# First tile's loads shared by two queues, and a first product in two halves

### What does this kernel compute?

```python
xt = jnp.transpose(x, (0, 2, 1))             # inputs.reshape(-1, F, D): had is D x F
had = jnp.einsum('bhd,bmd->bhmd', xt, xt)    # here B = 2048, F = 32, D = 64
had = had.reshape(B, F, D, D)
iu, ju = jnp.triu_indices(D, k=1)
V = had[:, :, iu, ju]
return V.reshape(B, -1)
```

### What was edited?

Each of the first tile's four loads is issued twice: SP loads samples 0 to 63 and ACT samples 64 to 127, and a product waits for both (the semaphore counts to 32). The first product, 4 fields by 4 rows by 32 columns (512 numbers per sample), becomes two of 2 fields each (256 numbers), each a piece with a store of its own. The pieces that release the second tile's loads are counted one higher.

```diff
--- before.py
+++ after.py
@@ -19,10 +19,11 @@
 
 
 LOADS = ((0, 0, 4), (0, 4, 8), (0, 8, 16), (0, 16, 32), (1, 0, 8), (1, 8, 16), (1, 16, 24), (1, 24, 32))
-SP_LOADS = (0, 2)
-ACT_FIRST_LOADS = (1, 3)
-
-ACT_LATER_LOADS = ((1, 4), (2, 5), (3, 6), (4, 7))
+
+SHARED_LOADS = (0, 1, 2, 3)
+SHARES = 2
+
+ACT_LATER_LOADS = ((2, 4), (3, 5), (4, 6), (5, 7))
 
 
 
@@ -52,7 +53,7 @@
 
 
 
-FIRST_ROWS = [square(0, 4, 0, 4), square(0, 4, 4, 8), square(4, 4, 0, 8),
+FIRST_ROWS = [square(0, 2, 0, 4), square(2, 2, 0, 4), square(0, 4, 4, 8), square(4, 4, 0, 8),
               ("triangle0", 0, 8, 0, 16, 8, 1, 0, 16), ("triangle1", 0, 8, 0, 16, 8, 1, 0, 16),
               ("triangle0", 0, 8, 0, 8, 8, 1, 0, 8), ("triangle1", 0, 8, 0, 8, 8, 1, 0, 8)]
 BANDS = [square(f, 4, j, j + 8) for j in (8, 16, 24) for f in (0, 4)]
@@ -64,7 +65,7 @@
 
 
 UNITS = [
-    (0, FIRST_ROWS, (1, 1, 1, 1, 1, 2)),
+    (0, FIRST_ROWS, (1, 1, 1, 1, 1, 1, 2)),
     (0, BANDS, (1, 1, 1, 1, 1, 1)),
     (0, squares(8, 4, 8), (1, 1, 1, 1, 2, 2)),
     (0, squares(16, 8, 8), (1, 1, 1, 1)),
@@ -134,14 +135,15 @@
         piece_stored = [ctx.enter_context(nc.semaphore(f"piece_stored{b}")) for b in range(BUFFERS)]
         slot_stored = [ctx.enter_context(nc.semaphore(f"slot_stored{s}")) for s in range(IN_FLIGHT)]
 
-        def load(engine, n):
+        def load(engine, n, p0=0, p1=P):
             t, j0, j1 = LOADS[n]
-            rows = bass.AP(x_dram.tensor, (t * X + j0 * ROW) * P, [[(j1 - j0) * ROW, P], [1, (j1 - j0) * ROW]])
-            engine.dma_start(x[:, t * X + j0 * ROW:t * X + j1 * ROW], rows).then_inc(rows_loaded[n], 16)
+            width = (j1 - j0) * ROW
+            rows = bass.AP(x_dram.tensor, (t * X + j0 * ROW) * P + p0 * width, [[width, p1 - p0], [1, width]])
+            engine.dma_start(x[p0:p1, t * X + j0 * ROW:t * X + j1 * ROW], rows).then_inc(rows_loaded[n], 16)
 
         def act_program(act):
-            for n in ACT_FIRST_LOADS:
-                load(act, n)
+            for n in SHARED_LOADS:
+                load(act, n, P // SHARES, P)
             for pieces, n in ACT_LATER_LOADS:
 
                 act.wait_ge(piece_computed, pieces)
@@ -175,14 +177,14 @@
                         _, f, fields, j, _, count, dj, _, _ = ops[n]
                         for m, (loaded_tile, j0, j1) in enumerate(LOADS):
                             if loaded_tile == t and m not in seen and (f + fields > j0 or j + (count - 1) * dj >= j0):
-                                dve.wait_ge(rows_loaded[m], 16)
+                                dve.wait_ge(rows_loaded[m], 16 * SHARES if m in SHARED_LOADS else 16)
                                 seen.add(m)
                         last = multiply(u, n)
                     last.then_inc(piece_computed, 1)
 
         def sp_program(sp):
-            for n in SP_LOADS:
-                load(sp, n)
+            for n in SHARED_LOADS:
+                load(sp, n, 0, P // SHARES)
             computed = paced = 0
             for u in range(PACED_FROM):
                 for c0, c1, _ in early_pieces(u):
```

### What did one profiled run look like?

One profiled execution on the slowest core, in us unless ns is written; L12 is line 12 of the kernel. 1 busy time (PEld: TensorE's weight loads), 2 busy tenths in 40 slices (PEclk: granted clock), 3 DMA queues, 4 the chain that ended last, 5 costly groups with the idle time before them and its releaser, 6 DMA issues.

```text
span 197.8 us, 231 instructions; the slowest of 8 cores (196.5 to 197.8 us)
## 1 busy us (share of the span) xinstructions
DVE 145.0 (73%) x127; POOL 0.2 (0%) x4
## 2 busy tenths in 40 slices
DVE  2999999999999999999999999999694000000000
POOL 0000000000000000000000000000000000000000
DMA  6999999999999999999999999999999999999996
GB/s 95 318 398 378 348 350 359 348 353 358 361 358 356 354 335 356 346 347 358 357 352 358 343 356 351 344 353 345 356 354 355 342 369 348 350 359 351 334 367 263
DMA packets 9650, 68.18 MB, mean 345 GB/s; under 512 B 1072, under 2 KB 1328, under 8 KB 4656
## 3 DMA queue, kind: packets, MB, share of 16 engines
q1 hardware_dynamic: 8784, 66.46, 95.9%
q10 hardware_dynamic: 864, 1.70, 2.8%
HBM read 2.10 MB, written 66.06 MB: 344 GB/s over the span
## 4 chain that ended last, share of the span: by engine, by line
DMA 42%; DVE 33%; issue 0%; SPq 0%; DVEq 0%
DMA unit_dram<-products 41%; DVE products L161 33%; DMA x<-x_dram 1%; SPq L201 0%; SPq L200 0%; DVEq L171 0%
## 5 line engine op out<-in xcount | busy, mean ns | idle before, releaser
L161 DVE TENSOR_TENSOR products<-x 128x256 f32<-128x256 f32 (+4 forms) x127 | 145.0, 1224 | 5.5 <-DMA x<-x_dram 3.6
L243 POOL MEMSET const-uint8-127<- 128x1 uint8 x1 | 0.1, 102 | 0.0
L243 POOL MEMSET const-bfloat16-1.0<- 128x1 bf16 x1 | 0.1, 101 | 0.0
L243 POOL MEMSET const-float32-0.0<- 128x1 f32 x1 | 0.1, 98 | 0.2 <-issue 0.2
L243 POOL MEMSET const-float32-1.0<- 128x1 f32 x1 | 0.1, 98 | 0.0
## 6 DMA issues: line engine op xcount, KB each, us to landing
unit_dram<-products SPq DMA_DIRECT2D x10, 1312.0 KB, 7.7
unit_dram<-products SPq DMA_DIRECT2D x9, 1344.0 KB, 7.6
unit_dram<-products SPq DMA_DIRECT2D x8, 1376.0 KB, 8.1
unit_dram<-products SPq DMA_DIRECT2D x14, 512.0 KB, 9.8
unit_dram<-products SPq DMA_DIRECT2D x6, 1024.0 KB, 15.1
unit_dram<-products SPq DMA_DIRECT2D x2, 2048.0 KB, 19.4
unit_dram<-products SPq DMA_DIRECT2D x4, 992.0 KB, 5.5
unit_dram<-products SPq DMA_DIRECT2D x1, 3200.0 KB, 22.2
```

Source lines behind the costliest of these rows:

```text
L161: return nc.vector.tensor_tensor(out, in0, in1, MULT)
L243: nc = bacc.Bacc("TRN2", target_bir_lowering=False, num_devices=CORES)
```

### What were the times without the change?

| what | value |
|---|---|
| time, median of 3 runs | 199.4 us (199.16 to 199.7) |
| time of the profiled execution | 199.18 us |
| its span, slowest core (core 1) | 197.8 us |
| spans of the 8 cores | 196.5 to 197.8 us |
| VectorE (DVE) busy | 145.0 us (73%), 127 instructions |
| DMA queue of SP (q1) | 66.46 MB, 95.9% of 16 engines' span |
| DMA queue of ACT (q10) | 1.70 MB, 2.8% |

### What did the forecast say?

It took the first load's wait and, from 7.2 us, the full DMA engines as the bounds; the first store about 0.5 us earlier, 0.3 to 0.4 us of it gained: 199.4 - 0.35, about 199.05 us, range 198.4 to 199.7 us.

### Did it help?

The edit cost 0.54% of the run time.

The time went from 199.49 us (median of 5) to 200.45 us (median of 5, 199.88 to 201.06): a ratio of 1.0054, with a 95% interval of 1.0033 to 1.0075. By this ratio the change costs about 1.07 us; the two medians differ by 0.96 us. The forecast was 199.05 us, between 198.4 and 199.7.

A forecast was written before the change was run, and what follows sets the result against it.

The forecast's parts named there:

- The end is set by when the DMA engines become full and by the bytes: Whole kernel: the sixteen DMA engines are full from 7.2 us on, at 396 and later 352 GB/s; VectorE only keeps ahead.
- Load 0 lands 0.2 to 0.3 us earlier: Kernel start: load 0 no longer shares the engines with load 1, saving a tenth of its 2.87 us.
- the first store comes about 0.5 us earlier: Kernel start: earlier landing of load 0 (0.2 to 0.3 us) together with the halved first product (0.27 us).
- A product of 256 columns: VectorE's halved first product: estimated 417 ns, from 684 ns for 512 columns; first store issued 0.27 us earlier than 4.35 us.
- Of the 0.5 us, 0.3 to 0.4 us are gained: End time: the part of the first store's 0.5 us lead expected to reach the end, called doubtful; 0.35 us taken.
- the hole before 4.4 us: Stretch before 4.4 us with the DMA engines at 31 GB/s, where an earlier store would count fully.
- The strongest way to the other side: SP queue: load 3's half (256 KB) delays the first store 0.7 us; with slower small packets, near 200.0 us; slower by over 0.3%: 0.14.

### Why was the prediction wrong?

**The main cause.** Sharing each of the four loads makes four issues on each queue out of two, and an issue for 64 samples takes 563 to 636 ns on SP (one on each of six cores 716 to 843 ns) where one for 128 samples took 371 to 421 ns. So loads 2 and 3, three quarters of the tile's bytes, are asked for between 1.9 and 2.9 us instead of at 1.16 us. From 2 to 4 us the cores moved 157 GB/s on average instead of 251 GB/s, and by 60 us a core was 0.436 MB behind, 1.24 us at 352 GB/s, beside a mean span 1.32 us longer. From 60 us on the DMA engines move about the same with either kernel (354 and 352 GB/s on core 1), so what is missing by then is not made up. With the loads left whole and only the second pair issued 0.9 us later, the kernel took 199.75 us against 199.18 us (1.0033, 1.0018 to 1.0048), and by 4 us about as many bytes were missing (0.227 MB, in the change 0.210 MB). That delay alone is about 0.66 of the 1.07 us (0.36 to 0.96 us), and 0.19 of the 0.436 MB missing by 60 us: the largest cause that a run isolates, about half of the loss.

The number of issues matters more than their length. With each load shared by columns, every issue was for 128 samples again and took about 0.42 us, loads 2 and 3 were asked for at 1.64 and 2.1 us, and the kernel still lost 0.50% (0.34 to 0.65%).

Point by point:

- *The end is set by when the DMA engines become full and by the bytes.* This held late in the kernel: from 60 to 141 us core 1 moved 354 GB/s after and 352 GB/s before. Early on, a full share does not settle the bytes: from 7.2 to 16 us the share was 1.04 in both kernels, and the cores moved 362 GB/s on average after the change and 402 GB/s before.
- *Load 0 lands 0.2 to 0.3 us earlier, the first store comes about 0.5 us earlier.* This held and was too small: over the cores VectorE's first product started at 3.24 us on average instead of 3.60 us, and the first store was issued at 3.69 us instead of 4.32 us. A product of 256 columns, estimated at 417 ns, took 419 and 424 ns on core 1.
- *Of the 0.5 us, 0.3 to 0.4 us are gained, because an earlier store in the hole before 4.4 us counts fully.* This is the step that failed. With the first product halved and the loads as before, the first store came 0.24 us earlier on average and nothing was gained (0.15% lost, 0.01 to 0.30%). The hole of 31 GB/s was read on core 1, and only four of the eight cores had one (5 to 72 GB/s; the others 218 to 305 GB/s from 3.6 to 4.4 us). Nor was it short of stores: loads 2 and 3 had been asked for and had not landed, and the change asked for them later. An early store of 128 KB starts the stores, but 0.21 MB of loads were missing by then. The forecast counted issues as free; the profile had their length (371 to 421 ns) and their place in the queue, and four in a row were simple to add up. The Trainium skill, in "DMA: Bandwidth & Descriptors", section "Issuing engines are not separate DMA queues", says that DMAs started by different engines run on the same 16 DMA engines, and that issuing from several saves only the sequencer's issue time. This case agrees and goes one step further: as both queues were in use before, the sharing saved no issue time, it put SP's last issue of a load off by 1.7 us (2.9 us against 1.2 us on core 4).
- *The strongest way to the other side: half of load 3 ahead of the first store on SP, near 200.0 us.* The time ended on that side, but not by that way. With loads 0 and 1 whole and loads 2 and 3 shared, the same half of load 3 stands ahead of the first store, and the kernel lost 0.22% (0.08 to 0.37%); the halved product alone, which it also has, lost 0.15% (0.01 to 0.30%).
- *Load 1 was not in the sum at all.* Its SP half landed at 5.15 us on core 1, and VectorE stood idle for 1.21 us. It looks like the cause, as it stands at the head of the chain of waits, and it is not the main one: with the loads as before and VectorE brought to its second product as late (5.25 us), the kernel lost 0.09% (-0.04 to 0.21%). And with each load shared by columns, four cores waited a second time and four did not, and their mean spans were 198.2 and 198.5 us, so the wait did not make the longer cores; that kernel lost 0.50%.
- *Where the halves go*, which the forecast left out, made no difference that the runs could show. The Trainium skill, in "SBUF — State Buffer", section "Door 1: The DMA port swizzle", says that partitions 0 to 63 reach only half of the memory's DMA ports. Here even samples on one queue and odd ones on the other lost 0.47% (0.31 to 0.63%), the same as halves of neighbouring samples within the intervals, while both halves were being loaded at the same time.

What stays open: the later issue accounts for about 0.33 of the 0.54% and for 0.19 of the 0.436 MB. It repeats the shortage by 4 us, but not the further loss of the change from 4 to 16 us. The halved product (0.15%, 0.08 MB behind by 60 us) and VectorE's wait (0.09%, 0.09 MB) would fill most of the rest, but sharing without the halving measured 0.59% (0.37 to 0.82%, 0.38 MB), so the parts do not simply add, and the intervals are too wide to share out the last 0.2%. Whether halves of 64 samples also arrive more slowly is not shown: from 2 to 3 us the change moved 175 GB/s and the kernel shared by columns 227 GB/s, but their times differ by less than the intervals. The tiny loads used to delay the second pair also bring transfers of their own, 1 KB each.

### What carries over to other kernels?

When the DMA engines are the limit from some point to the end, count the bytes they have moved by a fixed time, over all cores, before looking at who waits for whom: here 0.436 MB at 352 GB/s gave 1.24 us, beside 1.32 us of span. Over all kernels tried here the bytes missing by 60 us go with the time: 0.08 to 0.12 MB with a loss of 0.09 to 0.22%, 0.19 MB with 0.33%, 0.29 to 0.44 MB with 0.47 to 0.59%. Splitting a load over two queues that both already carry loads gained nothing here; it multiplies the issues in front of the later, larger loads, so at a kernel's start the larger loads should be asked for as early as the first need allows. The wait at the head of the chain of waits is a suspect, and delaying that engine by the same amount, with all else as before, is the test of it.

### What did the runs show of the hardware?

- An issue on SP took 536 to 685 ns for 64 samples in most cases, whether neighbouring or alternate, and 708 to 843 ns in the others; it took 371 to 432 ns for 128 samples of the same or half the length, and 406 to 419 ns for 16 samples of 64 B. The time does not follow the bytes, and 64 rows cost more than 128.
- When loads are asked for later, the rate falls for a while. With loads 2 and 3 issued at 2.1 us, the mean rate from 3 to 4.5 us was 54 GB/s, where it was 195 GB/s with the issue at 1.16 us; with every load shared by columns it was 53 GB/s.
- In the kernel before, one core of each pair (0 and 1, 2 and 3, and so on) moved 291 to 319 GB/s from 2 to 4 us and the other 179 to 206. With the first product halved alone it was again one of each pair (cores 0, 2, 5 and 7, 276 to 304 GB/s, the others 189 to 206), so a single core before and after can mislead. Why one of two is ahead was not tried.
- In the first microseconds the DMA share says little of the rate: it was 0.89 with 29 GB/s (core 4, loads shared by columns, 3 to 4.5 us), and 1.04 with 399 GB/s (core 4 of the kernel before, 8 to 12 us). Why so few bytes go with so high a share there was not tried.
